# A fused token encoder, attention and mixture of experts: statistics of the image rows in tiles of 128, those of the text rows apart, a reordered last expert, and output stores from two engines

**Profiler page.** How to read it: one execution, slowest core, us unless ns; L and a number is a source line. 1 busy time by engine, 2 the same in 40 slices (tenths; PEclk the granted TensorE clock), 3 DMA queues, 4 the chain that set the end, 5 groups by cost and what they waited for, 6 DMA issues and landing times.

```text
span 224.2 us, 4277 instructions
## 1 busy us (share of the span) xinstructions
PE 212.6 (95%) x1438; PEld 192.4 (86%) x1438; DVE 151.0 (67%) x406; ACT 112.9 (50%) x227; POOL 35.3 (16%) x61
## 2 busy tenths in 40 slices
PE   6989999999999998999898999999999999999992
PEld 2979998886899986785877897999999999999991
DVE  0168986899204465665769499698878787878763
ACT  2228855557752734431214576266655555555542
POOL 8011003543920524040004000000000000000000
PEclk9999999999999999999999999999999999999999
DMA  6997000000000000021000000655554544544303
GB/s 224 406 394 215 0 1 4 0 3 0 4 0 0 0 3 0 0 61 37 0 3 0 0 18 20 180 154 161 175 140 145 177 141 142 135 135 135 88 0 105
DMA packets 10225, 19.09 MB, mean 85 GB/s; under 512 B 1441, under 2 KB 4657, under 8 KB 10210
## 3 DMA queue, kind: packets, MB, share of 16 engines
q1 hardware_dynamic: 9632, 17.35, 24.7%
q10 hardware_dynamic: 578, 1.54, 1.9%
HBM read 18.25 MB, written 0.64 MB: 84 GB/s over the span
## 4 chain that ended last, share of the span: by engine, by line
PE 76%; DVE 15%; issue 2%; ACT 2%; DMA 2%; POOL 1%; DVEq 0%
PE bank L530 6%; PE bank L532 6%; PE bank L531 6%; PE bank L533 6%; PE bank L534 6%; PE bank L578 4%; PE bank L567 3%; PE bank L1018 3%; PE bank L690 3%; PE bank L1028 2%; PE bank L1019 2%; PE bank L1024 2%; PE bank L1020 2%; PE bank L648 2%; DMA patches<-in_patches 2%
## 5 line engine op out<-in xcount | busy, mean ns | idle before, releaser
L1342 ACT ACTIVATE hid_s<-hid 128x384 fp32r<-128x384 f32 x34 | 17.8, 525 | 28.1 <-DVE hid L1784 27.8
L1332 ACT ACTIVATE silu<-bank,expert_raw 128x384 f32<-128x384 f32 x34 | 19.6, 578 | 9.9 <-PE bank L534 9.7
L1766 DVE SCALAR_TENSOR_TENSOR gated<-bank,expert_raw,silu 128x384 f32<-128x384 f32 x32 | 19.6, 614 | 7.0 <-PE bank L534 6.6
L1790 DVE TENSOR_TENSOR hid_s<-hid,hid_s 128x384 fp32r<-128x384 f32 x34 | 18.6, 553 | 8.4 <-ACT hid_s L1342 8.3
L530 PE MATMUL bank<-tA,ug_w 128*128 128x384 f32 x68 | 23.1, 340 | 0.1
L533 PE MATMUL bank<-tB,ug_w 128*128 128x384 f32 x68 | 22.9, 337 | 0.0
L532 PE MATMUL bank<-tA,ug_w 128*128 128x384 f32 x68 | 22.9, 337 | 0.0
L531 PE MATMUL bank<-tA,ug_w 128*128 128x384 f32 x68 | 22.9, 337 | 0.0
L534 PE MATMUL bank<-tB,ug_w 128*128 128x384 f32 x68 | 22.9, 336 | 0.0
L567 PE MATMUL bank<-filler 128*128 128x512 bf16 x50 | 16.8, 412 | 1.3 <-POOL table L426 1.3
L1784 DVE TENSOR_TENSOR hid<-w_all,gated 128x384 f32<-128x384 f32 x30 | 16.5, 553 | 1.8 <-issue 1.7
(11 more groups left out here) (332 smaller groups left out, 541.5 us busy)
## 6 DMA issues: line engine op xcount, KB each, us to landing
w_all<-routing_weights SPq DMA_DIRECT2D x15, 384.0 KB, 3.7
expert_raw<-in_experts SPq DMA_DIRECT2D x17, 256.0 KB, 3.7
expert_raw<-in_experts SPq DMA_DIRECT2D x17, 97.0 KB, 1.9
patches<-in_patches SPq DMA_DIRECT2D x3, 384.0 KB, 7.4
ff_raw<-in_ff ACTq DMA_DIRECT2D x1, 768.0 KB, 7.4
kv_raw<-in_kv SPq DMA_DIRECT2D x1, 578.0 KB, 11.9
patch_w<-in_patch_w ACTq DMA_DIRECT2D x2, 288.0 KB, 4.0
ff_raw<-in_ff SPq DMA_DIRECT2D x1, 576.0 KB, 8.7
```

What stands on the lines that cost most here:

```text
L1332: a(silu[hf][:, :], bank[3 + 2 * hf][:, 0:H2N], ACT.Silu, bias=expert_raw[:, p, BU:BU + 1]).then_inc(s[f"silu{hf}"], 1)
L1342: a(hid_s[p][:, 0, H2N * hf:H2N * hf + H2N], hid[hf][:, :], ACT.Copy)\
L1766: v.scalar_tensor_tensor((hid if first else gated)[hf][:, :], bank[4 + 2 * hf][:, 0:H2N], expert_raw[:, p, BG:BG + 1], silu[hf][:, :], ALU ...
L1790: v.tensor_tensor(hid_s[p][:, 1, tok], hid[hf][:, :], f(hid_s[p][:, 0, tok]), ALU.subtract)\
```

**Starting point.**

| | us |
|---|---|
| median of 3 runs (lowest, highest) | 225.53 (224.13, 226.31) |
| profiled execution, on the device | 226.03 |
| its span in the trace | 224.2 |
| TensorE busy in the span | 212.6 |
| VectorE busy | 151.0 |
| ScalarE busy | 112.9 |
| POOL busy | 35.3 |
| TensorE's granted clock (share of full) | 1.0 |

**Computes.**

```python
# 1 tokens: 16x16 patches -> 64 tokens of 192 per image
x = layernorm(patches(image) @ patch_w + patch_b) * ln_g + ln_b + pe
y = attention_in_windows(ff(x)) + x      # 12 heads; ff: 192 -> 768 -> 192, gelu
h = ff(y) + y
h = concatenate([h, txt], axis=1)        # 96 rows per image
# 2 attention on normalised rows; only the 10 rows best by a selection logit get its result
n = (h - mean(h)) / sqrt(var(h) + eps)
p = softmax((n @ sel_w + sel_b) / temperature)[..., 1]
h = h + n + scatter(top_10(p), causal_attention(n) * p)
# 3 experts: 1 shared and 16 routed (4 per row, chosen in groups), hidden 128
m = (h - mean(h)) / sqrt(var(h) + eps)
out = h + shared(m) + sum_e w[:, e] * (silu(m @ Wu[e] + bu[e]) * (m @ Wg[e] + bg[e])) @ Wd[e] + w @ bd + sbd
```

**Modification.** Three things, with the changes to semaphores that they need.

1. **Statistics.** The image rows are no longer gathered in `h` first. VectorE adds the second feed-forward's result in place into `x1b` (128 partitions, one operation per half), takes moments of the two tiles, and normalises from `x1b` to `xn`. The image rows of `h` are copied from `x1b` by ScalarE, two copies per half; POOL's `hx` waits for them. The text rows' moments, power and normalisation are done for all eight images at once, ahead of the second feed-forward: VectorE's moments before `residual(1)`, POOL's power before its `x1b` of half 1, VectorE's normalisation after `residual(1)`. On TensorE `turn_logits(0)` goes ahead of `token_rows(3)`, `keys(0)` goes behind `turn_h` of half 1, and two fillers go.
2. **Last expert.** VectorE weighs both parts before it makes the low parts. TensorE does the products on the rounded rows of a part first; in part 1 `down_b` is replaced by two products of 64 columns, high and low weights apart, both into the lower half of `bank7`. So the upper half of `bank7` is complete after the expert before, and ScalarE copies it then.
3. **Stores.** ScalarE issues the store of `finA`, second half, itself.

```diff
-    "turn_h1": 1, "vk1": 1, "psel": 0, "pickT": 1, "pick": 1, "hot": 2, "xs": 2, "aq": 3, "as0": 0,
+    "turn_h1": 1, "vk1": 0, "psel": 0, "pickT": 1, "pick": 1, "hot": 2, "xs": 2, "aq": 3, "as0": 0,
...
-            sp.wait_ge(s["fin_moved"], 3)
-            sp.dma_start(d["out"][0:FA, H2N:T2], finA[:, H2N:T2]).then_inc(d_out, 16)
             sp.wait_ge(s["finB_done"], 2)
             sp.dma_start(d["out"][FA:DIM, H2N:T2], finB[:, H2N:T2]).then_inc(d_out, 16)
             sp.wait_ge(d_out, 80)
...
+            x1b_rows(0)
+            k = step(g.tensor_scalar(kv_w[:, 0, :], kv_raw[:, :], 1.0, 1.0, ALU.mult, ALU.mult))
+            after(k)
+            g.tensor_tensor(kv_w[:, 1, :], kv_raw[:, :], f(kv_w[:, 0, :]), ALU.subtract)\
+                .then_inc(s["small_split"], 1)
+            text = slice(IMG_TOK, TOK)
+            gp.wait_ge(s["small_split"], 3)
+            gp.wait_ge(s["text_done"], 1)
+            k = step(g.tensor_scalar(ve2[text, :], mv2[text, :, 1], EPS, 1.0, ALU.add, ALU.mult))
+            after(k)
+            g.tensor_tensor(rs2[text, :], ve2[text, :], minus_half[text, 0:1].to_broadcast([TOK - IMG_TOK, IMAGES]),
+                            ALU.pow).then_inc(s["rs_done"], 1)
+            gp.wait_ge(s["rs_done"], 3)
+            x1b_rows(1)
             for hf in range(2):
                 gp.wait_ge(s["mv2_done"], hf + 1)
-                rsqrt(ve2, mv2, rs2, 4 * hf, 4 * hf + 4, TOK, "rs_done")
+                rsqrt(ve2t, mv2t, rs2t, 2 * hf, 2 * hf + 2, 128, "rs_done")
                 gp.wait_ge(s["xn_done"], hf + 1)
+                gp.wait_ge(s["h_rows"], 2 * hf + 2)
                 b = slice(4 * hf, 4 * hf + 4)
                 g.tensor_tensor(hx[:, b, :], h[:, b, :], xn[:, b, :], ALU.add).then_inc(s["hx_done"], 1)
...
+            pe.wait_ge(s["text_done"], 1 + IMAGES)
...
             token_rows(2)
+            turn_logits(0)
             token_rows(3)
-            turn_logits(0)
-            keys(0)
-            keep_busy("turn_h1", bank[4])
             pe.wait_ge(s["xn_done"], 2)
             turn_h(xn, 1, bank[4], bank[5], "hT_ps")
+            keys(0)
             pe.wait_ge(s["lg_read"], 1)
             keep_busy("vk1", bank[6])
             logits_keys(1)
...
             for part in range(2):
+                tok = slice(H2N * part, H2N * part + H2N)
+                hi, lo = hid_s[0][:, 0, tok], hid_s[0][:, 1, tok]
                 pe.wait_ge(s["hid_hi"], 33 + part)
+                mm(sumA[part], dn_w[0][:, DOWN_HI["A"]], hi, **kw)
+                mm(sumA[part], dn_w[0][:, DOWN_LO["A"]], hi, **kw)
+                if part == 0:
+                    down_b(16, part, 0)
+                else:
+                    mm(sumB[part][0:FB, :], dn_w[0][:, DOWN_HI["B"]], hi, **kw)
+                    mm(sumB[part][0:FB, :], dn_w[0][:, DOWN_LO["B"]], hi, **kw)
                 pe.wait_ge(s["hid_lo"], 33 + part)
-                down_a(16, part, 0)
-                down_b(16, part, 0)
-                down_low(16, part, 0).then_inc(s["sum_done"], 1)
+                down_low(16, part, 0)
+                mm(sumA[part], dn_w[0][:, DOWN_HI["A"]], lo, **kw).then_inc(s["sum_done"], 1)
...
+            def image_rows(hf):
+                act.wait_ge(s["mv2_done"], hf + 1)
+                for i in range(2):
+                    first = HALF_IMG * hf + i
+                    a(h[0:IMG_TOK, first:first + 3:2, :], x1b[64 * i:64 * i + 64, 2 * hf:2 * hf + 2, :], ACT.Copy)\
+                        .then_inc(s["h_rows"], 1)
             hi_of_turned(bank[0][:, 0:H2N], bank[1][0:FB, 0:H2N], H2N, slice(0, H2N), "hT_ps", 1)
+            image_rows(0)
             logits_out(0)
             for b in range(HALF_IMG):
                 values_out(b)
             keys_chunk0(0)
             hi_of_turned(bank[4][:, 0:H2N], bank[5][0:FB, 0:H2N], H2N, slice(H2N, T2), "hT_ps", 2)
+            image_rows(1)
             logits_out(1)
             values_out(4)
             act.wait_ge(s["ld_done"], 1)
...
+            act.wait_ge(s["down_done"], 16)
+            a(fin_tmp[:, H2N:T2], bank[7][FB:128, 0:H2N], ACT.Copy).then_inc(s["fin_moved"], 1)
             act.wait_ge(s["sum_done"], 1)
             a(fin_tmp[:, 0:H2N], bank[2][FB:128, 0:H2N], ACT.Copy).then_inc(s["fin_moved"], 1)
             act.wait_ge(s["sum_done"], 2)
-            a(fin_tmp[:, H2N:T2], bank[7][FB:128, 0:H2N], ACT.Copy).then_inc(s["fin_moved"], 1)
             a(finA[:, H2N:T2], bank[1][:, 0:H2N], ACT.Identity, bias=col("sbdA", 128)).then_inc(s["fin_moved"], 1)
+            act.wait_ge(s["fin_moved"], 3)
+            act.dma_start(d["out"][0:FA, H2N:T2], finA[:, H2N:T2]).then_inc(d_out, 16)
...
+            def text_moments():
+                dve.wait_ge(d_txt, 16)
+                for b in range(IMAGES):
+                    k = step(v.bn_stats(st2[IMG_TOK:TOK, b, :], h[IMG_TOK:TOK, b, 0:DIM]))
+                after(k)
+                for b in range(IMAGES):
+                    last = v.bn_aggr(mv2[IMG_TOK:TOK, b, :], st2[IMG_TOK:TOK, b, :])
+                last.then_inc(s["text_done"], 1)
+            def text_rows():
+                dve.wait_ge(s["text_done"], 1)
+                dve.wait_ge(s["rs_done"], 3)
+                for b in range(IMAGES):
+                    v.tensor_scalar(xn[IMG_TOK:TOK, b, :], h[IMG_TOK:TOK, b, 0:DIM], mv2[IMG_TOK:TOK, b, 0:1],
+                                    rs2[IMG_TOK:TOK, b:b + 1], ALU.subtract, ALU.mult).then_inc(s["text_done"], 1)
+            def image_moments(hf):
+                dve.wait_ge(s["ff2_ps"], hf + 1)
+                dve.wait_ge(s["biased"], hf + 3)
+                ts = slice(2 * hf, 2 * hf + 2)
+                k = step(v.tensor_tensor(x1b[:, ts, :], v3(bank[4 * hf + 3][:, 0:2 * DIM], DIM), x1b[:, ts, :], ALU.add))
+                after(k)
+                for t in (2 * hf, 2 * hf + 1):
+                    k = step(v.bn_stats(st2t[:, t, :], x1b[:, t, :]))
+                after(k)
+                for t in (2 * hf, 2 * hf + 1):
+                    last = v.bn_aggr(mv2t[:, t, :], st2t[:, t, :])
+                last.then_inc(s["mv2_done"], 1)
+            def image_normal(hf):
+                dve.wait_ge(s["mv2_done"], hf + 1)
+                dve.wait_ge(s["rs_done"], hf + 4)
+                for t in (2 * hf, 2 * hf + 1):
+                    for i in range(2):
+                        p = slice(64 * i, 64 * i + 64)
+                        last = v.tensor_scalar(xn[0:IMG_TOK, 2 * t + i, :], x1b[p, t, :], mv2t[p, t, 0:1],
+                                               rs2t[p, t:t + 1], ALU.subtract, ALU.mult)
+                last.then_inc(s["xn_done"], 1)
             def normalise(src, mv, rs, dst, hf, done_mv, done_rs, done):
                 if done == "xn2_done":
@@ -1612,18 +1675,6 @@
...
-            dve.wait_ge(d_txt, 16)
+            text_moments()
+            residual(1)
+            text_rows()
             turned_lo(1, 4, bank[4], bank[5])
-            image_rows(0)
+            image_moments(0)
             k_temp = step(v.reciprocal(itemp[:, :], row("temp", 0, TOK)))
-            normalise(h, mv2, rs2, xn, 0, "mv2_done", 2, "xn_done")
+            image_normal(0)
             lo_of_turned(bank[0][:, 0:H2N], bank[1][0:FB, 0:H2N], slice(0, H2N), 5)
-            image_rows(1)
-            normalise(h, mv2, rs2, xn, 1, "mv2_done", 2, "xn_done")
+            image_moments(1)
+            image_normal(1)
...
-            expert(16, 0, more=False)
+            gate(16, 0, 0)
+            weigh(16, 0, 0)
+            down_lo(16, 0)
+            gate(16, 1, 0)
+            weigh(16, 1, 0)
+            hidden_lo(16, 0, 0)
+            hidden_lo(16, 1, 0)
             dve.wait_ge(s["sum_done"], 1)
             v.tensor_scalar(finA[:, 0:H2N], bank[0][:, 0:H2N], col("sbdA", 128), None, ALU.add)\
                 .then_inc(s["finA_done"], 1)
             for part in range(2):
                 tok = slice(H2N * part, H2N * part + H2N)
-                dve.wait_ge(s["fin_moved"], part + 1)
+                dve.wait_ge(s["fin_moved"], 2)
+                dve.wait_ge(s["sum_done"], part + 1)
                 v.scalar_tensor_tensor(finB[:, tok], bank[(2, 7)[part]][0:FB, 0:H2N], col("sbdB", FB),
                                        fin_tmp[:, tok], ALU.add, ALU.add).then_inc(s["finB_done"], 1)
```

More of the change, by code:

```diff
@@ L490, in _, with x1b_rows @@
                     .then_inc(s["s_norm"], 1)
-            for hf in range(2):
+            def x1b_rows(hf):
                 gp.wait_ge(s["x1_done"], hf + 1)
@@ L1584, in _ @@
             turned_lo(0, 3, bank[0], bank[1])
-            residual(1)
-            def token_moments(src, st, mv, hf, done_mv):
-                for b in range(HALF_IMG * hf, HALF_IMG * hf + HALF_IMG):
-                    k = step(v.bn_stats(st[:, b, :], src[:, b, 0:DIM]))
-                for b in range(HALF_IMG * hf, HALF_IMG * hf + HALF_IMG):
-                    if b == HALF_IMG * hf:
-                        after(k)
```

(4 more changed lines are left out.)

33 lines of the change are left out of this document (11 added, 22 removed).

**After the run.** Run time went down by 0.5%.

The changed kernel takes 224.24 us (median of 20 runs, 223.42 to 225.99), the kernel before 225.69 us (20 runs, 224.13 to 227.52). The ratio is 0.995, 95% interval 0.9928 to 0.9972: 0.5% faster. The profiled execution took 225.21 us with a span of 223.4 us, against 226.03 and 224.2.

The account below looks back on a forecast made before the run. The chain of waits bounds the first stretch (TensorE, then ScalarE's tA); the TensorE-busy expert loop only moves as a block. Tail -1.1 plus middle +0.3 gives -0.8 us: 224.7 us from 225.53, range 223.4 to 226.2.

Parts of the forecast that it names:

- Statistics in tiles: First stretch, VectorE: fewer moment operations and a shorter power make xn ready about 1.4 us earlier in each half.
- The text rows: VectorE's and POOL's text-row statistics fit into idle time around residual(1) and behind TensorE's cover: cost nothing, gain nothing.
- Moving keys(0): TensorE's keys(0) behind turn_h: ScalarE's akT still precedes its second tA, which stays at about 86.2; +0.04 us.
- VectorE's 1.4 us are therefore worth something only if TensorE comes to turn_h earlier: Second half: the earlier xn pays only through TensorE's new order, which starts turn_h near 83.9 instead of 85.30.
- POOL's hx beside the selection: Middle: later hx and avb on POOL hold up VectorE's selection chain; +0.25 us, ends 0 and +0.65.
- the first rival: Middle: POOL stays out of the way, copies come sooner or hx ends before lmax; -1.1, 224.4 us, chance 0.27.
- By that row `lmax` waits for the first `avb`: Selection chain: lmax waits 0.15 us for the first avb, ld 0.3 for the second; 0.4 us later, less slack 0.2.
- The row at 97 us: Trace evidence at 97.51: two dn_w splits take 1.72 us beside POOL's subtractions, against 0.42 with POOL idle.
- The last expert: Kernel's end: last product 0.38 us earlier, last store issued 1.17 us earlier; taken as -1.1 us, ends 0.4 and 1.2.
- the allowance for closer stores: Tail: four stores lie closer, 576 KB between 219.5 and 222.7, so 1.1 us was taken where the issue gave 1.17.
- the third rival: Tail: two queues at once don't land stores sooner, only the products' 0.4 is left; 225.4 us, chance 0.12.

Follow-up runs that it names:

- run 4: Changed kernel with ScalarE taking the turned tokens of half 1 ahead of keys(0)'s copy: 222.86 us, ratio 0.9936 to the kernel before.
- run 9: Changed kernel with keys(0) ahead of turn_h of half 1 again on TensorE, without the filler: middle 24.22 us against 24.69 (one profile).
- Run 6: Changed kernel with POOL's two avb written as a product of two tensors: middle 24.79 us against 24.69 (one profile).
- run 7: Kernel before with only the last expert's new order on VectorE and TensorE, fin_tmp and stores as before: tail 5.07 us, 0.33 less (one profile).
- run 3: Changed kernel with finA's second-half store issued by SyncE again, ahead of finB's: 224.36 us, ratio 0.9996 to the changed kernel; tail 4.86 us.

**Why the prediction was right.**

The forecast of 224.7 us stands 0.2% from the median, and the profiled span came out at 223.4 as said. Two of its terms were mis-sized, in opposite directions: the tail by 0.5 us too much gain, the selection by 0.25 us of hold-up that did not come. That the sum still fits is luck in part.

- **Statistics in tiles**: right in kind, the second power behind `hx` at 81.26, turn_h from 83.69 (said 83.9). `xn` was complete 1.23 us earlier where I had 1.59, mostly because it took 1.55 us for four where I had 1.24.
- **The text rows**: right. The normalisations took 3.11 us instead of 2.5 and ended 0.4 us later than said, under TensorE's cover. The whole excess is in the first of them: POOL's `x1b` of half 1, which the change puts right beside it, held it up for 0.7 us (last section). I had not asked what POOL does there.
- **Moving keys(0)**, +0.04 us: -0.03 by `tA` behind the first mark; right, and shown by runs 4 and 9 to hang on the order of `akT` and `tA`. But the sentence "VectorE's 1.4 us are therefore worth something only if TensorE comes to turn_h earlier" failed as used: I took the new order as the means to that. With keys(0) left ahead TensorE comes to turn_h 0.5 us earlier too (17.80 against 18.30 us behind the first mark, in run 9), since the wait for the first `xn` and the filler are gone, and there the two are worth 0.53 us. I had these two pieces (0.2 us and the filler) in hand and didn't add them up for the order that was dropped.
- **POOL's hx beside the selection**, +0.25 us: measured 0, the first rival's condition (`hx` ends before `lmax`), though by 0.01 us only. The step that failed is "By that row `lmax` waits for the first `avb`". The row at 97 us is of a subtraction that reads two tensors; `avb` reads one tensor and a column, and held up nothing. Run 6, with two tensors read, has the hold-up; run 4 has it from `hx`. The Trainium skill, "SBUF — State Buffer", section "Who interferes with whom", names any GpSimd instruction that reads SBUF; here `avb` does read `ones` from SBUF and started first, and `lmax` took its usual 0.17 us. The measurement decides.
- **The last expert**, -1.1 us: the products 0.36 of 0.38, the issue of the last store 1.16 of 1.17, and the time from there to the end 0.54 us longer instead of 0.1. The term that failed is the allowance for closer stores. I had the sum (576 KB in 3.2 us) and the evidence for the third rival's queueing beside it, and let two landings of 2.1 us with gaps between the pairs speak for four without. Measured: -0.59 us, of which 0.33 from the order (run 7), 0.21 from the early fin_tmp (run 3 against 7) and 0.05 from the second queue. The third rival's mechanism was thus half right.

The sum said -1.1 + 0.3 = -0.8 us. Measured were -0.59 in the tail, -0.06 in the middle and -0.03 over the experts, -0.68 us, and 0.18 of scatter in the front filled the rest. The upper end of the range, 226.2 us, is 0.2 us above what its own terms give (225.53 + 0.5).

**What to carry to other kernels.**

When an engine's result comes earlier, walk on to the next in-order engine that reads it, and ask what stands ahead of the read in that engine's program: here one line's place on ScalarE (`akT` ahead of `tA`) decided over 0.88 us, and 1.35 us once `hx` was out of the way too, which the reordering on TensorE alone had turned into a wait. Price stores at the end of a kernel by their bytes together with the issue of the last one: 576 KB issued within 1.1 us end when the DMA engines are through, and issuing the last one 0.61 us earlier moved the end by 0.05 us. When a row is taken as the price of a conflict, compare the operand kinds as well as the engines.
